# Moving the shared experts' low parts to VectorE and reordering the weight splits of a mixture-of-experts stage

### What is the reference?

```python
def _swiglu_stacked(x, w1, b1, w2, b2, w3, b3):
    p1 = jnp.einsum('btd,ndh->nbth', x, w1) + b1[:, None, None, :]
    p2 = jnp.einsum('btd,ndh->nbth', x, w2) + b2[:, None, None, :]
    glu = jax.nn.silu(p1) * p2
    return jnp.einsum('nbth,nhd->nbtd', glu, w3) + b3[:, None, None, :]
scores = jax.nn.softmax(x @ gate_w + gate_b, axis=-1)
weights, indices = jax.lax.top_k(scores, K)
routed_all = _swiglu_stacked(x, rw1, rb1, rw2, rb2, rw3, rb3)
out_bted = jnp.transpose(routed_all, (1, 2, 0, 3))
gathered = jnp.take_along_axis(out_bted, indices[..., None], axis=2)
routed = jnp.sum(weights[..., None] * gathered, axis=2)
shared = _swiglu_stacked(x, sw1, sb1, sw2, sb2, sw3, sb3).mean(axis=0)
return shared + routed
```

### What does the change do?

The low parts of units 1 to 5 (shared experts) go from GpSimd to VectorE, with a semaphore of their own; unit 0 and the units from the first tile on stay on GpSimd. The scatter of rows follows unit 0 instead of unit 1, and VectorE's work for the owners of spare tiles goes from unit 1 to unit 2. Both halves of the next tile's up weights are split behind the first unit of a tile (the second half stood behind the second unit), and the halves of the next attention's weights stand behind the second units of tiles 0, 2, 4, 6, 7 and 8. TensorE makes the last tile's down product ahead of the last two shared units instead of behind them, and ScalarE's high parts and evictions there are reordered to suit. One semaphore of the gate's chain is folded into another.

```diff
--- before.py
+++ after.py
@@ -868,7 +868,7 @@
     raw12_loaded, raw3_loaded = [sem(f"raw12_loaded{i}") for i in range(RING)], sem("raw3_loaded")
     raw12_gathered, raw3_gathered = [sem(f"raw12_gathered{i}") for i in range(RING)], sem("raw3_gathered")
     hi12_done, lo12_done, hi3_done, lo3_done = sem("hi12_done"), sem("lo12_done"), sem("hi3_done"), sem("lo3_done")
-    gl_done, lgt_done, gt_done, lg_done = sem("gl_done"), sem("lgt_done"), sem("gt_done"), sem("lg_done")
+    gl_done, lgt_done, gt_done = sem("gl_done"), sem("lgt_done"), sem("gt_done")
     step, exp_done, sel_done, wts_done = sem("step"), sem("exp_done"), sem("sel_done"), sem("wts_done")
     pos_done, slots_done, spares_done = sem("pos_done"), sem("slots_done"), sem("spares_done")
     wtt_done, wt_done = sem("wtt_done"), sem("wt_done")
@@ -877,6 +877,7 @@
     xhi_done, xlo_done = sem("xhi_done"), sem("xlo_done")
     up_done, silu_done, g_done = sem("up_done"), sem("silu_done"), sem("g_done")
     ghi_done, glo_done, down_done = sem("ghi_done"), sem("glo_done"), sem("down_done")
+    early_lo_done = sem("early_lo_done")
     y_done, y_stored = sem("y_done"), [sem(f"y_stored{i}") for i in range(2)]
     yt_done, back_done, gathered = sem("yt_done"), sem("back_done"), [sem(f"gathered{b}") for b in range(NB)]
     shared_added, sum_step = sem("shared_added"), sem("sum_step")
@@ -892,12 +893,12 @@
 
     extra = [half for n in range(4) for half in both("next", n)]
     after = {0: [("w", 1, 0)], 1: [("w", 1, 1)], 2: [extra.pop(0)], 3: [extra.pop(0)],
-             4: [("w", NSH, 0)], 5: [("w", NSH, 1), extra.pop(0)]}
+             4: [("w", NSH, 0)], 5: [("w", NSH, 1)]}
     for j in range(NTILES):
         u = FIRST + 2 * j
-        after[u], after[u + 1] = [("w", NSH + j + 1, 0)], [("w", NSH + j + 1, 1)]
-        if extra:
-            after[u + 1].append(extra.pop(0))
+        after[u] = both("w", NSH + j + 1)
+        if j in (0, 2, 4, 6, 7, 8):
+            after[u + 1] = [extra.pop(0)]
     ring = both("w", 0) + [item for u in range(len(units)) for item in after.get(u, [])]
     place = {item: n for n, item in enumerate(ring)}
     k.moe_down_done, k.raw_split, k.raw_splits = down_done, lo12_done, len(ring) - SPLIT
@@ -944,6 +945,11 @@
         if kind == "shared":
             return g_hi[e][:, h, :], g_lo[e][:, h, :]
         return tuple(t[e % 2][:, 2 * h:2 * h + 2, :].rearrange("p f t -> p (f t)") for t in (tg_hi, tg_lo))
+
+    def wait_low(engine, u):
+        if u > 0:
+            engine.wait_ge(early_lo_done, min(u, FIRST - 1))
+        engine.wait_ge(glo_done, 1 + max(u - FIRST + 1, 0))
 
     def bias(e, i, h):
         n = i * KF + h
@@ -1027,10 +1033,11 @@
                 gather(place[item] + RING)
             if u in w3_after:
                 gather3(w3_after[u] + 1)
-            pool.wait_ge(ghi_done, u + 1)
-            hi, lo = hidden(u)
-            pool.tensor_tensor(lo, g[u % 2][:], hi.bitcast(F32), ALU.subtract).then_inc(glo_done, 1)
-            if u == 1:
+            if u == 0 or u >= FIRST:
+                pool.wait_ge(ghi_done, u + 1)
+                hi, lo = hidden(u)
+                pool.tensor_tensor(lo, g[u % 2][:], hi.bitcast(F32), ALU.subtract).then_inc(glo_done, 1)
+            if u == 0:
                 scatter_rows()
                 gather_biases()
         pool.wait_ge(y_stored[0], 16 * ((NTILES + 1) // 2))
@@ -1043,7 +1050,7 @@
     def scalar(act):
         act.wait_ge(gl_done, 1)
         act.activation(lgt, pw[0][:], ACT.Identity, bias=gb[:]).then_inc(lgt_done, 1)
-        act.wait_ge(step, 2)
+        act.wait_ge(step, 3)
         act.activation(lg[:], lg[:], ACT.Exp).then_inc(exp_done, 1)
 
         def gate(u):
@@ -1093,20 +1100,25 @@
 
         for u, (kind, j, i) in enumerate(units):
             gate(u)
-            if u > 0:
+            if u > 0 and u not in (FIRST, LAST):
                 hidden_hi(u - 1)
-            if kind == "tile" and i == 0:
-                rows_high(j + 1)
-            for item in after.get(u, []):
+            items = after.get(u, [])
+            for n, item in enumerate(items):
                 split_hi(act, item)
+                if n == 0 and kind == "tile" and i == 0:
+                    rows_high(j + 1)
             if u in w3_after:
                 down_high(w3_after[u])
             if u == FIRST - 1:
+                hidden_hi(u)
                 rows_high(0)
+            if u == LAST - 1:
+                hidden_hi(u)
             if kind == "tile" and i == 1:
                 rows_out(j - 1)
+            if u == LAST - 1:
+                rows_out(NTILES - 1)
         hidden_hi(len(units) - 1)
-        rows_out(NTILES - 1)
         act.wait_ge(down_done, NTILES + NSH)
         act.activation(yt[0][:], po[0][:], ACT.Copy, scale=1.0 / NSH).then_inc(yt_done, 1)
 
@@ -1132,8 +1144,7 @@
 
         def shifted():
             dve.wait_ge(gt_done, 1)
-            dve.tensor_scalar(lg[:], pw[1][:].rearrange("p (b e) -> p b e", b=NB)[:, :, 0:NE], 1.0, None, ALU.mult).then_inc(lg_done, 1)
-            dve.wait_ge(lg_done, 1)
+            link(dve.tensor_scalar(lg[:], pw[1][:].rearrange("p (b e) -> p b e", b=NB)[:, :, 0:NE], 1.0, None, ALU.mult))
             link(dve.tensor_reduce(col[:, 0, :], lg[:], AX.X, ALU.max))
             link(dve.tensor_tensor(lg[:], lg[:], over(0), ALU.subtract))
 
@@ -1190,7 +1201,7 @@
             kind, e, h = units[u]
             dve.wait_ge(silu_done, u + 1)
             if u - 1 > 0:
-                dve.wait_ge(glo_done, u - 1)
+                wait_low(dve, u - 2)
             if kind == "shared":
                 last = dve.scalar_tensor_tensor(g[u % 2][:], p2[u % 2][:], b12[:, e, KF + h:KF + h + 1], s1[u % 2][:], ALU.add, ALU.mult)
             else:
@@ -1201,6 +1212,11 @@
                     last = dve.scalar_tensor_tensor(g[u % 2][:, s], p2[u % 2][:, s], bias(e, 1, 2 * h + n), s1[u % 2][:, s], ALU.add, ALU.mult)
             last.then_inc(g_done, 1)
 
+        def hidden_lo(u):
+            dve.wait_ge(ghi_done, u + 1)
+            hi, lo = hidden(u)
+            dve.tensor_tensor(lo, g[u % 2][:], hi.bitcast(F32), ALU.subtract).then_inc(early_lo_done, 1)
+
         def rows_low(j):
             if j < NTILES:
                 dve.wait_ge(xhi_done, j + 1)
@@ -1214,21 +1230,25 @@
             product(u)
             if u == 0:
                 slots()
+            if 2 <= u < FIRST:
+                hidden_lo(u - 1)
             if u == 1:
+                weights()
+            if u == 2:
                 owners()
-                weights()
             if u == KF:
                 dve.wait_ge(wtt_done, 1)
                 dve.tensor_scalar(wt, pw[1][0:EC, :], 1.0, None, ALU.mult).then_inc(wt_done, 1)
-            if kind == "tile" and i == 0:
-                rows_low(j + 1)
-            for item in after.get(u, []):
+            for n, item in enumerate(after.get(u, [])):
                 split_lo(dve, item)
+                if n == 0 and kind == "tile" and i == 0:
+                    rows_low(j + 1)
             if u in w3_after:
                 m = w3_after[u]
                 dve.wait_ge(hi3_done, m + 1)
                 dve.tensor_tensor(w3_lo[m % 2][:], raw3[:], w3_hi[m % 2][:].bitcast(F32), ALU.subtract).then_inc(lo3_done, 1)
             if u == FIRST - 1:
+                hidden_lo(u)
                 rows_low(0)
         dve.wait_ge(down_done, NTILES + NSH)
         dve.tensor_scalar(yt[1][:], po[1][:], 1.0 / NSH, None, ALU.mult).then_inc(yt_done, 1)
@@ -1305,7 +1325,7 @@
                 return
             m = 1 + j
             pe.wait_ge(lo3_done, m + 1)
-            pe.wait_ge(glo_done, FIRST + 2 * (j + 1))
+            wait_low(pe, FIRST + 2 * j + 1)
             if j > 0:
                 pe.wait_ge(y_done, j)
             else:
@@ -1360,7 +1380,7 @@
         up(4)
         up(5)
         pe.wait_ge(lo3_done, 1)
-        pe.wait_ge(glo_done, KF)
+        wait_low(pe, KF - 1)
         for f in range(KF):
             last = down_shared(0, f, False)
         last.then_inc(down_done, 1)
@@ -1372,12 +1392,12 @@
             turn_rows(j + 1)
             up(FIRST + 2 * j + 1)
             down_tile(j - 1)
+        down_tile(NTILES - 1)
         up(LAST)
         up(LAST + 1)
-        down_tile(NTILES - 1)
         pe.wait_ge(lo3_done, NTILES + 2)
         for f in range(KF):
-            pe.wait_ge(glo_done, LAST + f - 1 if f >= 2 else LAST)
+            wait_low(pe, LAST + f - 2 if f >= 2 else FIRST - 1)
             last = down_shared(1, f, f == KF - 1)
         last.then_inc(down_done, 1)
         pe.wait_ge(yt_done, 2)
```

### Where does the old version spend its time?

The page is one execution under the profiler, slowest core; times in us unless marked ns, Lnnn a source line. Parts: engine busy times, 40 slices in busy tenths (PEclk is TensorE's granted clock), DMA queues, the critical chain, the costliest instruction groups (busy, mean ns, idle before and its releaser), DMA issues.

```text
span 492.8 us, 6913 instructions; the slowest of 8 cores (478.6 to 492.8 us)
## 1 busy us (share of the span) xinstructions
PE 412.8 (84%) x2454; PEld 348.2 (71%) x2454; DVE 311.5 (63%) x640; ACT 238.5 (48%) x431; POOL 123.6 (25%) x147
## 2 busy tenths in 40 slices
PE   1989999786397999999999953899989799999664
PEld 1757777665266988999999842577889677999432
DVE  3796765639153566655555526757796987767494
ACT  2650377535224466655665510456353563645263
POOL 5351122105822122244533263501020500000000
PEclk9999999879767688888888885799999999999889
DMA  7990000033851577775762243200010600000001
GB/s 141 295 274 1 2 1 1 1 85 97 219 163 56 171 222 227 214 219 174 229 209 69 65 114 141 119 2 0 1 44 2 255 0 1 2 0 2 0 0 44
DMA packets 23589, 47.58 MB, mean 97 GB/s; under 512 B 4474, under 2 KB 14340, under 8 KB 23172
## 3 DMA queue, kind: packets, MB, share of 16 engines
q1 hardware_dynamic: 21396, 40.32, 27.8%
q0 software_dynamic: 2160, 6.83, 4.3%
HBM read 39.80 MB, written 7.34 MB: 96 GB/s over the span
## 4 chain that ended last, share of the span: by engine, by line
PE 43%; DVE 17%; issue 8%; ACT 6%; POOL 4%; POOLq 0%; ACTq 0%; DVEq 0%
PE c_p L113 6%; PE c_p L115 5%; PE c_p L114 5%; PE d_pj L113 2%; PE e_sc L2118 2%; PE d_pj L115 2%; PE d_pj L114 2%; DVE c_w_lo L940 2%; POOL moe_rows L1007 2%; PE e_po L2147 2%; DVE ca_w_lo L940 2%; ACT c_w_hi L934 2%; PE e_pj L113 2%; PE e_pj L114 1%; PE e_pj L115 1%
## 5 line engine op out<-in xcount | busy, mean ns | idle before, releaser
L1032 POOL TENSOR_TENSOR ct_tg_lo<-c_g,ct_tg_hi 128x512 fp32r<-128x512 f32 x22 | 28.4, 1293 | 71.5 <-ACT ct_tg_hi L1069 71.4
L113 PE MATMUL c_p<-c_t_hi,ca_w_hi 128*128 128x256 f32 x96 | 30.9, 322 | 4.1 <-DVE ca_w_lo L940 4.1
L1201 DVE SCALAR_TENSOR_TENSOR c_g<-c_p,ca_b,c_s 128x256 f32<-128x256 f32 x32 | 14.0, 480 | 31.2 <-ACT c_s L1061 30.7
L113 PE MATMUL c_p<-c_t_hi,c_w_hi 128*128 128x256 f32 x80 | 26.3, 329 | 7.1 <-DVE c_w_lo L940 7.1
L1061 ACT ACTIVATE c_s<-c_p,ca_b 128x256 f32<-128x256 f32 x32 | 13.4, 471 | 38.2 <-PE c_p L115 38.2
L115 PE MATMUL c_p<-c_t_hi,ca_w_lo 128*128 128x256 f32 x96 | 29.8, 311 | 0.0
L114 PE MATMUL c_p<-c_t_lo,ca_w_hi 128*128 128x256 f32 x96 | 29.8, 310 | 0.0
L113 PE MATMUL c_pw<-c_w_hi,ct_tg_hi 128*128 128x256 f32 x88 | 26.6, 303 | 0.0
L114 PE MATMUL c_pw<-c_w_lo,ct_tg_hi 128*128 128x256 f32 x88 | 26.6, 302 | 0.0
L115 PE MATMUL c_pw<-c_w_hi,ct_tg_lo 128*128 128x256 f32 x88 | 26.6, 302 | 0.0
L113 PEld LDWEIGHTS c_p<-c_t_hi,ca_w_hi 128*128 128x128 f32 x96 | 21.6, 225 | 6.1 <-DVE ca_w_lo L940 5.2
(11 more groups left out here) (437 smaller groups left out, 1348.3 us busy)
## 6 DMA issues: line engine op xcount, KB each, us to landing
ca_raw<-in_moe_w SPq DMA_DIRECT2D x32, 512.0 KB, 11.1
ca_raw<-in_attn_w SPq DMA_DIRECT2D x8, 512.0 KB
moe_rows<-ca_xn SPq DMA_DIRECT2D x1, 2816.0 KB, 20.8
ca_xn<-moe_rows SPq DMA_DIRECT2D x11, 256.0 KB
moe_outs<-c_yrow SPq DMA_DIRECT2D x11, 256.0 KB
es_wall<-in_L_xattn_Wkv SPq DMA_DIRECT2D x1, 1024.0 KB, 8.1
fw_w_raw<-in_L_ffn_w_gate SPq DMA_DIRECT2D x1, 1024.0 KB, 6.9
fw_w_raw<-in_L_ffn_w_up SPq DMA_DIRECT2D x1, 1024.0 KB, 9.0
```

Source lines behind the costliest of these rows:

```text
L113: e.matmul(out, w_hi, x_hi, start=first, stop=False)
L1032: pool.tensor_tensor(lo, g[u % 2][:], hi.bitcast(F32), ALU.subtract).then_inc(glo_done, 1)
L1201: last = dve.scalar_tensor_tensor(g[u % 2][:, s], p2[u % 2][:, s], bias(e, 1, 2 * h + n), s1[u % 2][:, s], ALU.add, ALU.mult)
```

### What were the times without the change?

| | us |
|---|---|
| median of 3 runs | 493.29 |
| lowest, highest | 485.98, 529.53 |
| the profiled execution | 494.6 |
| its span on the slowest core (6) | 492.8 |
| span of the other cores | 478.6 to 489.2 |
| mean granted TensorE clock, core 6 | 0.883 |
| mean granted clock, cores 0 to 5 | 0.938 to 0.951 |
| busy on core 6: TensorE, VectorE, ScalarE, GpSimd | 412.8, 311.5, 238.5, 123.6 |

### What happened to the run time?

The kernel now needs 3.3% less time.

| | before | changed |
|---|---|---|
| median of 10 runs, us | 493.83 | 476.3 |
| lowest, highest, us | 485.98, 529.53 | 471.41, 482.49 |
| ratio to before (95% interval) | | 0.967 (0.958 to 0.976) |
| the profiled execution: span of the slowest core, us | 492.8 | 474.9 |

The changed kernel is 17.5 us faster by the medians. The forecast was 469 us, from a sum of 22 us; the time lies in its range.

The account below looks back on a forecast made before the run. TensorE was taken to bound the mixture-of-experts stage, 9.24 us busy of 10 in the tile loop. Terms of -10, -10 and -2 us sum to -22, 493.3 to 471 us; put at 469 us, range 456 to 481 us.

Parts of the forecast that it names:

- The wait on GpSimd: Before shared expert 0's down projection: TensorE's 8.6 us wait for GpSimd's low part goes, following products gain about 2; -10 us.
- the first tile's rows do not take its place: At the first tile: the scatter starts one unit earlier, so the first rows should not replace the wait on GpSimd.
- The shared down products themselves run faster: After shared expert 0's wait: clock there was 0.57; without the hole the following products run faster, about 2 us.
- The tile loop: Mixture-of-experts tiles: TensorE waits 12.0 us for low parts of up weights; splitting the second half a unit earlier gains 10.
- The deduction for late loads: In the tile loop: loads have one period less slack in some tiles, so 10 us of the 12 are taken.
- The clock as a rival: Tile loop: denser TensorE gets less clock, late loads stall tiles, loop gives nothing; 488 us, within 2% (chance of within 2%: 0.09).
- The tail: Last tile's down product before the last two units: store and gathers start earlier, against two waits of about 1 us; -2 us.

### Why was the prediction right, and where one of its terms was wrong?

**The main cause.** The kernel became 17.5 us faster (493.8 to 476.3 us, ratio 0.967, 0.958 to 0.976) because two waits of TensorE went: with both halves of a tile's up weights split behind the first unit ahead of it, the tile loop fell from 113.4 us to 98.9 us on cores at full granted clock and from 121.4 to 108.1 us on cores at 0.81; and with the low parts of units 1 to 5 on VectorE the first shared down product came 10.6 us sooner (30.9 to 20.3 us behind the gate). The weight splits are the larger part. Made alone, they brought the kernel to 477.0 us against 492.7 (ratio 0.972, 0.960 to 0.983); the low parts alone to 490.6 us. Below, undisturbed cores are those with a mean granted clock of 0.935 or more.

**The wait on GpSimd (forecast -10 us).** The forecast was that TensorE's 8.6 us of wait for a low part on GpSimd go once these low parts are on VectorE, and that the first tile's rows do not take its place, since their scatter starts a unit earlier. Right in what goes, wrong in the rows. The eight scatters start 3.6 us sooner behind the gate (9.3 instead of 12.9 us), but TensorE is ready for the rows 4.7 us before they used to land: 26.0 us behind the gate on cores at full clock, where the load of the rows had landed at 30.7 us before (four cores, 29.3 to 31.6). And the scatters were issued in 13.5 us instead of 11.6. So TensorE waits 2.7 us on average for the first tile's rows, from 1.9 to 3.5. After it the clock is at its lower level for a while, as it was before: 0.50 in these rows of core 4 of the changed kernel, which is 1.2 GHz.

```profile
135.00:140.00 5.00, 4.96 (x9) 2.12 (x10) 0.69 (x1) 0.60 (x1) 0.00 (x0) 0.50 0.74 139
140.00:145.00 5.00, 5.00 (x24) 5.00 (x25) 0.00 (x0) 0.00 (x0) 0.00 (x0) 0.50 0.38 144
```

The shared down products themselves run faster, as forecast: on core 4 of the changed kernel 24 of them go from 125.47 to 131.9 us at a granted clock of 0.81, where core 6 before took 136.58 to 145.5 us at 0.60. But what was gained there is lost again behind the new wait. In the profile this term nets 9 us on cores at full clock (10.6 less 1.0 and 0.5). Made alone it was worth only 3.1 us on undisturbed cores, as rows came later still (4.4 us lost there) and the loop began at the low clock (2.3 us); on top of the weight splits it was worth 6.9 us (467.9 to 461.0 us, with the last tile's down product behind the last two units as before).

**Why the scatter stretched.** Most issues of a scatter take 0.96 us; some took 1.3 to 2.1 us in the stretch of the changed kernel where VectorE was busy 9.88 us of 10. With two weight splits and their loads moved out of this stretch, eight issues took 11.4 us instead of 13.5, and TensorE's wait fell to 0.7 us. The traces part the two. In the kernel before, five microseconds without any work of VectorE but with the DMA engines busy to 0.98 had issues of 0.96 us (core 6, stretch and two of the issues):

```profile
125.00:130.00 5.00, 3.02 (x12) 2.14 (x10) 0.00 (x0) 2.81 (x4) 3.78 (x5) 0.81 0.98 250
```

```profile
125.38 0.96 POOL L1007 DMA_INDIRECT moe_rows<-ca_xn,c_slot_row  x1 [0.30 <-issue]
126.65 0.96 POOL L1007 DMA_INDIRECT moe_rows<-ca_xn,c_slot_row  x1 [0.31 <-issue]
```

Of the 512 scatters in the eight profiles, 73 had no instruction of VectorE beside them and took 0.96 to 0.97 us, 64 of them with the DMA engines busy to over 0.8. All 259 that took more than 1.05 us had a low part of weights (128x1024) on VectorE beside them for at least 0.2 us; the 135 without one took at most 0.99 us. So it is VectorE's weight splits that go with the stretch, and not the transfers. The Trainium skill, "GPSIMD Engine Reference", section 1 (Specifications), says that GpSimd shares its SBUF interfaces with VectorE, with contention where a VectorE instruction has two SBUF inputs. The low parts and the splits are such instructions, so by that page the stretch would come from both; the traces agree for the splits (0.96 us alone, up to 2.10 us beside them), but 58 scatters with at least 0.3 us of a product's low part (128x512) and under 0.05 us of a split beside them took 0.96 to 0.97 us. No run here kept the loads and took only VectorE's work away.

**The tile loop (forecast -10 of 12 us).** The forecast was that the loop gives back 10 of the 12.0 us in which TensorE waited for low parts of up weights, 2 us being lost to late loads. The mechanism was right, the size too small: 14.5 us in the profile at full clock, 13.3 at 0.81. The 12.0 us were read on a core at 0.81. On a core at full clock TensorE is faster (86 products in ten busy microseconds against 77, in the changed kernel) while a low part of weights takes VectorE 1.34 us on average on both (before), so the waits were 16.3 us there (9.7 and 6.6), and nearly all went: 1.3 to 2.0 us were left. The deduction for late loads was real on some cores only: with the weight splits alone moved the loop took 98.5 us on the best core and 105.0 us on the worst, where ScalarE waited 7.9 us for gathered weights and 5.7 us for loaded ones. The kernel before had 113.0 to 114.1 us on cores at full clock, so the change traded a fixed wait for a smaller one that varies.

**The clock as a rival.** The strongest way to the other side was that a denser TensorE is granted less clock. In the profiles it was not: the loop's clock was 0.81 at 9.24 us busy of 10 and 0.81 at 10.00 us busy, and 1.00 on the other cores in both kernels, two cores standing at 0.81 in each. The Trainium skill, "TensorE: Matmul & The Clock Gate", section "Seeing it yourself", names 13/16 (0.8125) as a limit of a whole die once three of its cores run dense products. The level agrees with these rows. Its reach does not: cores 6 and 7 before, and 4 and 5 of the changed kernel, stood at 0.81 while the other two cores of their die ran at 1.00. How often cores are held there may still differ: a mean clock under 0.9 was seen on 26 of 104 cores in 13 executions of the changed kernel, and on 2 of 56 in seven of the kernel before, made at another time, but on 6 of 8 in one more. No run shows whether denser work brings it on. It did not show in the medians: the slowest core lies 12 us above the undisturbed ones in both kernels (493.8 and 481.6, 476.3 and 464.2 us).

**The tail (forecast -2 us): the step that failed.** It was said that with the last tile's down product ahead of the last two units its store and the gathers start earlier, and that 5.1 us of wait shrink by more than the new waits of TensorE cost. The first half is true for the store only. The gathers stand in GpSimd's program behind the low parts of the last two units, which come after the last up products whatever the tail's order; the first gather was issued 0.15 us behind them, and the time from the last shared down product to the last sum stayed at 13.8 us (14.2 before). Little could have been won: in the kernel before the first gather waited for the store only 1.5 to 2.2 us longer than for those low parts, on core 6

```profile
286.94 0.96 POOL L1041 DMA_INDIRECT cy_yg<-moe_outs,c_slot_row  x1 [1.84 <-DMA moe_outs<-c_yrow]
```

The costs came in full: the stretch from the tiles' last up product to the last shared down product went from 18.4 to 21.5 us, with a new wait of 2.1 to 2.5 us for the last tile's low part. With the old tail put back the changed kernel took 471.9 us, and 3.2 us less on undisturbed cores. With the new tail and the last two low parts on VectorE it took 470.6 us, and the last stretch fell to 8.3 us on the best cores. So the sign was wrong: +3 to +4 us instead of -2.

**The sum.** On undisturbed cores the runs part the whole: the weight splits alone 13.7 us (481.6 to 467.9), the low parts on top of them 6.9 (to 461.0), the new place of the last tile's down product -3.2 (to 464.2), 17.4 us in all, where the forecast had 10, 10 and 2. The first two terms were wrong by 3.7 and 3.1 us in opposite ways and nearly cancel, and the tail, 5.2 us off, makes up what is missing from 22. So the whole came out better than its terms, and that part is luck. These medians rest on 21 to 62 cores each, in four to 13 executions: when whole executions are drawn again at random, the low parts alone come out at 1.4 to 5.6 us, on top of the splits at 3.6 to 9.1, and the tail at 0.8 to 6.1. By the profile's stretches at full clock it is -10.6 and +1.5 before the loop, -14.5 in it, +3.1 and -0.4 behind it, 20.9 us in all; 16.9 us at 0.81. Why the medians over all executions give less than the profile at full clock is not shown.

### What carries over to other kernels?

Where an engine takes work off a queue, look next at what else stands in that queue: here the scatter became the bound of the first tile, the weight splits beside it stretched it, and the gathers of the sum stayed behind two low parts, so that an earlier store alone brought nothing. A wait for a producer of fixed speed is longer on cores whose consumer is granted more clock (16.3 against 12.0 us here), so a term read on a core at 0.81 was too small for the others. A row that shows VectorE idle says little if the new work falls elsewhere: it was busy 4.68 us of 10 where it was read, and 9.88 of 10 where the low parts then ran. And before a product is pulled forward, ask what covered the latency of its own operands: the last two units had done that for the last tile.

### What did the runs show of the hardware?

In the changed kernel's profile cores 0, 2 and 6 reached the gate at about 115 us and the others at about 105. The stretch that made it lies ahead of all that was changed. Core 0 of the changed kernel, and under it core 0 of the kernel before, from 30 to 50 us:

```profile
30.00:50.00 20.00, 20.00 (x63) 14.47 (x64) 7.59 (x12) 1.56 (x3) 3.39 (x4) 0.51 0.33 76
```

```profile
30.00:50.00 20.00, 20.00 (x114) 14.78 (x114) 14.42 (x32) 2.31 (x5) 6.40 (x8) 1.00 0.36 115
```

For 20 us the core was granted 0.51 of the clock, while TensorE was busy without a gap, and made 63 products instead of 114, which costs it about 10 us for good. It was seen on 9 of 48 cores in the profiles of the two kernels and of the four experiments on single parts and the tail, on none of the kernel before. In the two later profiles, with two splits fewer and with the scatter a unit later, four and six cores stood at 0.81 from 30 us on, and some of them at 0.50 to 0.60 for a while; the kernel before, run beside them, had six cores at a mean clock of 0.875 to 0.893. By the clocks alone the kernel before may have the slow stretch too: in five of seven executions measured beside the experiments its slowest core took 489.3 to 493.7 us at a mean clock of 0.918 to 0.926, where most of the others had 0.94 to 0.95 and 477 to 485 us. What brings it on is not settled. If it is the same stretch, the slowest of eight cores carried it in five of seven executions, so a change of a few microseconds is better read from stretches of like cores than from the time.
